# GIN mean square as a quadratic form, split features, and written-out first and last iterations

### What is the reference?

```python
def gin(x, adjacency, epsilon, W1, b1, rms_weight, W2, b2):      # H = 512
    agg = epsilon * x + einsum('bnm,bmd->bnd', adjacency, x)
    h = einsum('bnd,dh->bnh', agg, W1) + b1
    var = mean(square(h), axis=-1, keepdims=True)
    h = silu(h * rsqrt(var + 1e-6) * rms_weight)
    return einsum('bnh,hd->bnd', h, W2) + b2

def attention(feats, adj_mat, fc_w, fc_b, q_w, q_b, k_w, k_b, fp_w, fp_b):   # 8 heads
    feat_proj = (feats @ fc_w + fc_b).reshape(bs, n, HEADS, dim).transpose(0, 2, 1, 3)
    logits = (feat_proj @ q_w + q_b) + swapaxes(feat_proj @ k_w + k_b, -1, -2)
    masked = leaky_relu(logits + (1.0 - adj_mat[:, None]) * -1e9, 0.01)
    out = softmax(masked, axis=-1) @ feat_proj
    return sigmoid(out.transpose(0, 2, 1, 3).reshape(bs, n, HEADS * dim) @ fp_w + fp_b + feats)
```

### Which lines change?

The mean square of the GIN hidden values is no longer summed over 512 squares; with z the aggregated features it is z'(W1 W1')z + 2 (W1 b1)'z + b1'b1, where the 128 x 128 matrix `gram`, `gram_lin` and `rms_bias` are prepared once. The RMS scale and the RMS weight go into the evacuation of the hidden values, which moves from ScalarE to VectorE; the clamp stays on VectorE, in two double-width pieces. The head features take three products in the type float32r (high x high, high x low, low x high) instead of one in fp32. Selector rows (`key_rows`) are filled on ScalarE instead of GpSimd. Loads are ordered and awaited by need, part of them issued from ScalarE's queue. Every engine has an own sequence for the first three and the last three iterations, and another order in the iterations between.

```diff
-            def sum_squares(t, n):                                   # GpSimd
-                a, b = ((0, 1), (2, 3), (0, 2))[n]
...
-                pool.tensor_tensor(sq[:, a, :], sq[:, a, :], sq[:, b, :], ALU.add)\
-                    .then_inc(l_sum.semaphore, 1)
-            def rms_scale(t, b):
-                pool.wait_ge(l_rms.semaphore, l_rms.at(t))
-                pool.tensor_tensor(hid[:, b, :], hid[:, b, :], rms_b[:, :], ALU.mult).then_inc(l_g.semaphore, 1)
-            def prepare_rows():
...
-                for q in range(2):
-                    for h in range(HEADS):
-                        for c in range(R):
-                            last = pool.tensor_scalar(key_rows[q][:, h, c * P:(c + 1) * P], ones[0:QROWS, :],
-                                                      select[:, 2 + HEADS + h:3 + HEADS + h], 1.0, ALU.mult, ALU.mult)
+            def prepare_rows(q):                                     # ScalarE
+                act.wait_ge(p_load, 16 * 9)
+                act.wait_ge(p_pool, 4)
+                for h in range(HEADS):
+                    last = act.activation(key_rows[q][:, h, :].rearrange("p (r n) -> p r n", r=R),
+                                          ones[0:QROWS, :].unsqueeze(1).to_broadcast([QROWS, R, P]), ACT.Identity,
+                                          bias=select[:, 2 + HEADS + h:3 + HEADS + h], scale=0.0)
+                last.then_inc(p_rows, 1)
-            def hid_evac(t, b):
-                act.wait_ge(l_hid_ps.semaphore, l_hid_ps.at(t, b + 1))
-                act.activation(hid[:, b, :], ps_l[b % 2][:, :], ACT.Identity, bias=b1_sb[:, b:b + 1])\
-                    .then_inc(l_hid.semaphore, 1)
-            def square(t, b):
-                act.wait_ge(l_hid.semaphore, l_hid.at(t, b + 1))
-                act.activation(sq[:, b, :], hid[:, b, :], ACT.Square).then_inc(l_sq.semaphore, 1)
+            def features_high(t):
+                act.wait_ge(l_tr.semaphore, l_tr.at(t))
+                act.activation(ht_high[:, :], ps_l[0][:, :], ACT.Relu)
-            def silu_clamp(t, b):                                    # VectorE
-                dve.wait_ge(l_g.semaphore, l_g.at(t, b + 1))
-                dve.tensor_scalar(sq[:, b, :], hid[:, b, :], rmsw_sb[:, b:b + 1], FLOOR, ALU.mult, ALU.max)\
-                    .then_inc(l_cl.semaphore, 1)
+            def square_terms(t):
+                dve.wait_ge(l_kz_ps.semaphore, l_kz_ps.at(t))
+                dve.scalar_tensor_tensor(out=zq[:, :], in0=ps_l[0][:, :], scalar=gram_lin[:, 0:1], in1=zt[:, :],
+                                         op0=ALU.add, op1=ALU.mult).then_inc(l_zq.semaphore, 1)
+            def silu_clamp(t, i):
+                dve.wait_ge(l_hid.semaphore, l_hid.at(t, 2 * i + 2))
+                dve.tensor_scalar(sq[:, 2 * i:2 * i + 2, :], hid[:, 2 * i:2 * i + 2, :], FLOOR, None,
+                                  ALU.max).then_inc(l_cl.semaphore, 1)
+            def hid_evac(t, b):
+                dve.wait_ge(l_hid_ps.semaphore, l_hid_ps.at(t, b + 1))
+                if b == 0:
+                    dve.wait_ge(l_rms.semaphore, l_rms.at(t))
+                dve.scalar_tensor_tensor(out=hid[:, b, :], in0=ps_l[b % 2][:, :], scalar=b1_scaled[:, b:b + 1],
+                                         in1=rms_b[:, :], op0=ALU.add, op1=ALU.mult).then_inc(l_hid.semaphore, 1)
+            def features_low(t):
+                dve.wait_ge(l_ht.semaphore, l_ht.at(t))
+                dve.scalar_tensor_tensor(out=ht_low[:, :], in0=ps_l[0][:, :], scalar=0.0,
+                                         in1=ht_high[:, :].bitcast(fp32), op0=ALU.max, op1=ALU.subtract)\
+                    .then_inc(l_low.semaphore, 1)
+            def quadratic(t):                                        # TensorE
+                pe.wait_ge(l_zt.semaphore, l_zt.at(t))
+                mm(ps_l[0][:, :], gram[:, :], zt[:, :]).then_inc(l_kz_ps.semaphore, 1)
+            def squares_sum(t):
+                pe.wait_ge(l_zq.semaphore, l_zq.at(t))
+                mm(ps_l[1][:, :], ones[:, :], zq[:, :]).then_inc(l_ss_ps.semaphore, 1)
-                mm(ps_l[k % 2][:, :], ht_l[:, rows], w_heads[:, cols])\
+                mm(ps_l[k % 2][:, :], ht_high[:, rows], w_high[:, cols], stop=False)
+                mm(ps_l[k % 2][:, :], ht_high[:, rows], w_low[:, cols], start=False, stop=False)
+                mm(ps_l[k % 2][:, :], ht_low[:, rows], w_high[:, cols], start=False)\
                     .then_inc(l_g_ps.semaphore, 1)
-            for t in range(PAIRS + 3):
-                body(t, t % 2, t)
+            opening()
+            for t in range(3, PAIRS):
+                body(t, t % 2)
+            closing()
```

More of the change, by code:

```diff
@@ L344, in keys @@
             def keys(pair, q):
+                if pair == 0:
+                    sp.wait_ge(p_rows, 2)
                 sp.wait_ge(l_cols.semaphore, l_cols.at(pair))
@@ L350, in keys, with opening, body, closing @@
                         .then_inc(l_rows.semaphore, 16)
[L352 to L359, removed]
+            def opening():
+                load_adj(1, 1)
+                load_adj(2, 0)
+                load_x(1)
+                load_x(2)
+                keys(0, 0)
+                load_x(3)
+                load_adj(3, 1)
+            def body(t, p):
+                keys(t - 2, p)
+                store(t - 3, 0)
+                if t + 1 < PAIRS:
                     load_x(t + 1)
+                store(t - 3, 1)
+                if t + 1 < PAIRS:
                     load_adj(t + 1, 1 - p)
[L362 to L366, removed]
+            def closing():
+                keys(PAIRS - 2, 0)
+                keys(PAIRS - 1, 1)
+                store(PAIRS - 3, 0)
+                store(PAIRS - 3, 1)
+                store(PAIRS - 2, 0)
+                store(PAIRS - 2, 1)
+                store(PAIRS - 1, 0)
+                store(PAIRS - 1, 1)
+            iterations(opening, body, closing)
             for g in range(2):
@@ L533, in _, with opening @@
-            iterations(pool, body)
+            def opening():
+                mask(0, 0)
+                mix_up(0)
+                residual0(0, 0)
+                residual1(0, 0)
+                residual_bias(0, 0)
+                diagonal(0, 0)
+                mix_up(1)
+                residual0(1, 1)
+                mask(1, 1)
+                silu_block(0, 0)
+                silu_block(0, 1)
+                silu_block(0, 2)
+                silu_block(0, 3)
+                diagonal(1, 1)
+                residual1(1, 1)
+                residual_bias(1, 1)
+                mix_up(2)
+                residual0(2, 0)
+                normalise(0, 0)
+                normalise(0, 1)
+                normalise(0, 2)
+                silu_block(1, 0)
+                silu_block(1, 1)
+                silu_block(1, 2)
+                silu_block(1, 3)
+                normalise(0, 3)
+                diagonal(2, 0)
+                residual1(2, 0)
@@ L834, in _, with opening @@
-            iterations(act, body)
+            def opening():
+                adj_evac(0, 0, 0)
+                rstd_e(0, 1)
+                adj_evac(0, 0, 1)
+                row_sums(0, 0)
+                relu_t0(0)
+                degree_roots(0)
+                prepare_rows(0)
+                prepare_rows(1)
+                gate_sigmoid(0)
+                elu_exp(0)
+                rstd_e(0, 2)
+                rstd_e(0, 3)
+                rstd_e(1, 1)
+                adj_evac(1, 1, 0)
+                softplus(0)
+                adj_evac(1, 1, 1)
+                row_sums(1, 1)
+                degree_roots(1)
+                relu_t0(1)
+                rstd_l(0, 1)
+                gate_sigmoid(1)
+                zt_evac(0)
+                elu_exp(1)
+                rms(0)
+                rstd_e(1, 2)
+                silu_exp(0, 0)
+                rstd_e(1, 3)
+                silu_exp(0, 1)
+                silu_ln(0, 0)
+                silu_ln(0, 1)
+                silu_sig(0, 0)
+                rstd_e(2, 1)
+                silu_sig(0, 1)
+                softplus(1)
+                adj_evac(2, 0, 0)
+                rstd_l(0, 2)
+                adj_evac(2, 0, 1)
+                row_sums(2, 0)
+                relu_t0(2)
+                features_high(0)
+                degree_roots(2)
+                relu_t3(0)
+                rstd_l(1, 1)
+                cols_evac(0, 0)
+                g_evac(0, 0, 0)
+                g_evac(0, 0, 1)
+                gate_sigmoid(2)
+                g_evac(0, 0, 2)
+                g_evac(0, 0, 3)
+                g_evac(0, 0, 4)
+                g_evac(0, 0, 5)
+                g_evac(0, 0, 6)
+                elu_exp(2)
+                g_evac(0, 0, 7)
+                exp(0, 1, 0)
+                exp(0, 1, 1)
+                zt_evac(1)
+                exp(0, 0, 0)
+                exp(0, 0, 1)
+                rstd_e(2, 2)
+                exp(0, 2, 0)
```

(254 more changed lines are left out.)

1302 lines of the change are left out of this document (813 added, 489 removed).

### Where does the old version spend its time?

The page is one execution under the profiler, slowest core; times in us unless marked ns, Lnnn a source line. Parts: engine busy times, 40 slices in busy tenths (PEclk is TensorE's granted clock), DMA queues, the critical chain, the costliest instruction groups (busy, mean ns, idle before and its releaser), DMA issues.

```text
span 1080.2 us, 20272 instructions
## 1 busy us (share of the span) xinstructions
PE 946.1 (88%) x6012; PEld 736.7 (68%) x6012; DVE 882.2 (82%) x3486; ACT 865.5 (80%) x2385; POOL 802.2 (74%) x1145
## 2 busy tenths in 40 slices
PE   2764776989999999999899999999998999999897
PEld 1532545767786867677777778686776778686776
DVE  3546459989898989899898989898989989897773
ACT  2124447989898989899898989998998989889785
POOL 0124768788878788797888787888978887888765
PEclk9756688999999999999999999999999999999998
DMA  3000000010101010010101010100101010000000
GB/s 101 30 0 29 1 1 30 2 36 7 36 6 36 7 34 9 2 35 8 35 7 36 6 36 6 36 7 2 35 7 35 7 35 6 6 7 7 6 12 11
DMA packets 31849, 20.38 MB, mean 19 GB/s; under 512 B 4345, under 2 KB 31484, under 8 KB 31740
## 3 DMA queue, kind: packets, MB, share of 16 engines
q1 hardware_dynamic: 31740, 19.10, 6.1%
HBM read 14.50 MB, written 4.19 MB: 17 GB/s over the span
## 4 chain that ended last, share of the span: by engine, by line
DVE 38%; PE 31%; POOL 11%; ACT 9%; issue 9%; SPq 1%; DMA 1%; POOLq 0%; DVEq 0%; ACTq 0%
PE ps_e L1290 8%; PE ps_l L1290 8%; DVE S L1121 6%; PE ps_o L1486 6%; DVE S L1133 4%; DVE h_e L917 3%; PE ps_t L1471 3%; POOL S L475 2%; DVE xn_e L917 2%; POOL key_rows L465 2%; DVE sq L1057 2%; DVE st_e L906 2%; PE ps_s L1290 2%; POOL mix L413 2%; POOL mix L415 2%
## 5 line engine op out<-in xcount | busy, mean ns | idle before, releaser
L475 POOL TENSOR_SCALAR S<-S,rc 128x256 f32<-128x256 f32 x512 | 324.2, 650 | 0.0
L1486 PE MATMUL ps_o<-G,ET 128*128 128x128 f32 x2048 | 267.6, 280 | 3.3 <-ACT ET L678 2.2
L1486 PEld LDWEIGHTS ps_o<-G,ET 128*128 128x128 f32 x2048 | 249.5, 193 | 21.1 <-issue 10.4
L668 ACT ACTIVATE S<-S,nm 128x256 f32<-128x256 f32 x512 | 253.4, 498 | 2.7 <-DVE S L1133 2.7
L1121 DVE CUSTOM_DVE_ANT_0 S<-ps_s,M 128x256 f32<-128x256 f32 x512 | 190.3, 415 | 5.4 <-issue 5.1
L678 ACT ACTIVATE ET<-ps_t 128x512 f32<-128x512 f32 x256 | 146.6, 586 | 16.5 <-PE ps_o L1486 14.7
L1133 DVE SCALAR_TENSOR_TENSOR S<-S 128x1024 f32<-128x1024 f32 x128 | 158.5, 1239 | 0.0
L1471 PE MATMUL ps_t<-ident,S 128*128 128x128 f32 x1024 | 148.1, 277 | 11.2 <-POOL S L475 6.4
L1471 PEld LDWEIGHTS ps_t<-ident,S 128*128 128x128 f32 x1024 | 119.2, 143 | 32.4 <-issue 15.7
L1290 PE MATMUL ps_l<-w_heads,ht_l 128*128 128x512 f32 x256 | 130.1, 620 | 0.0
L443 POOL TENSOR_TENSOR hid<-hid,sq 128x512 f32<-128x512 f32 x64 | 80.1, 1286 | 40.4 <-ACT sq L641 40.4
(11 more groups left out here) (148 smaller groups left out, 1905.3 us busy)
## 6 DMA issues: line engine op xcount, KB each, us to landing
A<-in_adj_dram SPq DMA_DIRECT2D x16, 512.0 KB, 4.2
x_in<-in_x_dram SPq DMA_DIRECT2D x16, 256.0 KB, 2.7
out_dram<-res SPq DMA_DIRECT2D x32, 128.0 KB, 3.5
key_rows<-qk_cols SPq DMA_DIRECT2D x48, 8.0 KB
hid<-in_L_gnn_fc_w_dram SPq DMA_DIRECT2D x1, 512.0 KB
sq<-in_L_gnn_fp_w_dram SPq DMA_DIRECT2D x1, 512.0 KB
w_sb<-in_L_gnn_W_dram SPq DMA_DIRECT2D x2, 256.0 KB
w_proj<-in_L_gnn_theta_dram SPq DMA_DIRECT2D x1, 64.0 KB
```

The lines of the kernel that those rows point to most:

```text
L475: last = pool.tensor_scalar(row, row, rc[u % SB][:, k:k + 1], 1.0, ALU.mult, ALU.mult)
L668: ins = act.activation(row, row, ACT.Exp, bias=nm[u % SB][:, k:k + 1], scale=-1.0, accum_out=sm[u % SB][:, k:k + 1])
L1486: last = pe.matmul(ps_o[:, (HALVES * g + i) * D:(HALVES * g + i + 1) * D], ET[j][:, m, i * P:(i + 1) * P], G[q][:, HALVES * g + m, h, :], ...
```

### How fast was the old version?

| | us |
|---|---|
| time, median of 3 runs (1081.2 to 1082.11) | 1081.66 |
| the profiled execution, its own time | 1082.0 |
| the profiled execution, its span | 1080.2 |
| TensorE (PE) busy | 946.1 (88%) |
| VectorE (DVE) busy | 882.2 (82%) |
| ScalarE (ACT) busy | 865.5 (80%) |
| GpSimd (POOL) busy | 802.2 (74%) |
| TensorE clock granted, mean | 0.953 of full |

### What was expected?

The prediction took VectorE to bound each middle pair at about 57.3 us, with TensorE near 56, and expected 58.1 per pair. Sum: 1081.7 - 14 (middle) - 18 (selector rows) - 7 (loads, packing) - 10 (closing) = 1033 us, range 1003 to 1065.

### What happened to the run time?

Change in run time: -7.5%.

The changed kernel takes 1000.98 us (median of 4 runs, 998.33 to 1001.14) against 1081.76 us; the ratio is 0.9248, 95% interval 0.9232 to 0.9264.

What follows compares the result with a forecast made beforehand.

Steps and rivals of the forecast that it cites:

- The opening: Start of the kernel, before the middle pairs: selector rows moved to ScalarE save 18 us, ordered loads and tighter packing 7 more.
- the closing: Last iterations: an own sequence saves 10 us, since the drain still follows softmax and transposes.
- The 13 middle pairs: Iterations between opening and closing: 58.1 us per pair instead of 59.2, 13 x 1.1 = 14 us saved.
- VectorE's new work: Six added passes over 128x512 per pair, 0.69 us each, 4.1 us; joined clamps give back some 0.4.
- the lighter GpSimd: GpSimd, relieved of seven passes per pair, might cost VectorE less than the 57.3 us bound; no size given.
- 0.31 us per rounded product of 512 columns: TensorE's head features per pair: three products in the rounded type at the bf16 rate, 24 x 0.31 = 7.5 us.
- 8.1 us for the eight fp32 ones: TensorE's old head-features products: 1.02 us each, eight per pair, replaced so that TensorE stays near 56 us.
- The strongest way to slower: Middle pairs: VectorE keeps 5.6 us of waits atop 57.3, pair 62.9, kernel 1095 us; slower overall had chance 0.10.
- 18 for the rows: Opening: filling selector rows, 22.4 us on GpSimd's chain, costs a few us on ScalarE; 18 us gained.
- 7 for loads and packing: Opening: loads in order of need and steps packed tighter give 7 us more.

### Why was the prediction wrong?

**The forecast and the outcome.** The forecast was 1033 us, 1003 to 1065; the time is 1000.98 us, so the direction was right and the gain, 81 us instead of 49, was under-read. The opening was forecast to save 25 us and saved 27.0, the closing 10 and 7.1. The 13 middle pairs were forecast at 58.1 us each and take 55.65: 32 us, all of the miss. In VectorE's terms the forecast pair was 57.3 us of work and 0.8 of waits, and the measured one is 54.4 and 1.25. The work was mis-sized, not the waits.

**The step that failed.** I summed VectorE's new work onto its old busy time (53.6 + 4.1 - 0.4) and let it bound the pair at 57.3 us, "less whatever the lighter GpSimd, relieved of seven passes, stops costing it", and gave that no number. That step failed: the relief was put at nothing and is about 3 us per pair. The main cause of the measured outcome is that VectorE's own passes got shorter once GpSimd no longer ran the seven passes (three sums of squares, four scalings) beside them. With seven two-input passes of 128x512 put on GpSimd in the changed kernel at about those places, their output unused, VectorE's busy time rises by 3.35 us per pair to 57.75, the pair by 3.44 to 59.09 and the kernel from 1000.98 to 1048.51 us. So with such passes left there the middle would have gained next to nothing over the 59.25 of before. The six new passes of 4.4 us on VectorE were paid for the most part by passes of its own that got shorter. Taken out of the kernel before, the same seven passes lowered VectorE's busy time from 54.0 to 51.4 us. Not all of the relief is theirs: one group of normalising passes (`xn_l<-XH`) stayed at 457 ns with the seven left out, ran beside GpSimd's one-input scaling of `S`, and fell to 344 only in the changed kernel, whose order moved it elsewhere.

**It could have been read.** The profile of the kernel before has, on one engine, two lengths for one operation and shape (count, then busy us, mean ns):

```profile
L1057 DVE TENSOR_SCALAR sq<-hid,rmsw_sb 128x512 f32<-128x512 f32 x64 | 40.5, 672 | 2.4 <-POOL hid L439 2.4
L917 DVE TENSOR_SCALAR h_e<-X,mv_e,rs_e 128x128 f32<-128x128 f32 x64 | 39.9, 684 | 2.0 <-ACT rs_e L570 2.0
L917 DVE TENSOR_SCALAR xn_e<-x_in,mv_e,rs_e 128x128 f32<-128x128 f32 x64 | 17.6, 339 | 0.0
L968 DVE TENSOR_SCALAR elu<-mix 128x512 f32<-128x512 f32 x16 | 6.8, 427 | 43.7 <-POOL mix L415 43.7
```

The estimate from them, per pair: four `h_e` passes at 684 instead of 339 ns are 1.4 us too long, the other two stretched groups (453 and 483 ns) 1.0, and four clamps at 672 instead of 427 ns 1.0, in all 3.4. Then 57.3 - 3.4 = 53.9 us, near the 54.4 measured. It takes for granted that all of the stretch goes, which the rows before the change could not promise.

**The Trainium skill on this.** Its page "SBUF — State Buffer", section "Who interferes with whom", says that VectorE and GpSimd share one pair of SBUF ports, that `tensor_scalar` in a two-port mode can take it, and that a VectorE instruction outside those modes with at most one SBUF input doesn't contend. The rows agree: with the added GpSimd passes the SBUF-to-SBUF `tensor_scalar` passes went from 344 to 631 ns (`h_e`) and from 282 to 680 (`zf`), while the new evacuations, which take one input from PSUM, stayed at 738 and 732. The page also says that whoever issues first has the pair for its whole instruction, and that the other is blocked until then. Two places are near to that. In the kernel before, the `h_e` pass that began 0.09 us ahead of a GpSimd sum of 1.28 us took 1.45 us instead of 0.34 and ended 0.08 us after that sum. In the changed kernel, a GpSimd addition (`mix`) that began 0.14 us after a VectorE pass with two SBUF inputs took 2.21 us instead of 1.27, 0.94 more, while 1.07 of that pass were left. Which of two instructions issued first no row shows.

**TensorE was right for the pair, wrong in size.** The forecast took 0.31 us per rounded product of 512 columns and 8.1 us for the eight fp32 ones, and left TensorE near 56 us per pair. Measured are 54.1 us, with 0.23 to 0.24 us from start to start of rounded products without a break and 0.79 us for three in the mean. At 56 us TensorE would itself have held the pair above the 55.65 reached. With fp32 head features in the changed kernel TensorE was busy 55.1 of a 56.0 us pair and the kernel took 1007.05 us, 6 more: the rounded type accounts for 0.9 us of TensorE's busy time. Why its other products take some 2 us less than the sum had them stays open.

**The waits.** The strongest way to slower was that VectorE would keep its idle time of some 5.6 us per pair (5.3 over the 13 pairs); it kept 1.25. In what was tried, that needed work and order together. The new work in the old order of the middle iterations, with the transfers in their old order too, took 1111.09 us, VectorE idling 9.2 of 62.7 us in one pair at full clock; the old mean square in the new order took 1158.14 us, with TensorE's granted clock at 0.94 over the 13 pairs. Neither half is a gain by itself in the placing tried, so the 81 us can't be split between "work" and "order" by adding two numbers. What is shown is that this order had VectorE idle 1.25 us only with the new, shorter path (one product, one VectorE pass, one sum), and that GpSimd's passes decide whether VectorE then has 54.4 or 57.75 us to do. Whether another order could carry the old work is open.

**The opening.** The rows for selecting keys stood on the chain for 22.4 us on GpSimd. On ScalarE sixteen activations did them in 9.9 us beside other work, off the chain. The 27.0 us saved are near the forecast's 25, but its split into 18 for the rows and 7 for loads and packing was not tried. The sum had no term for the seven GpSimd passes here, and leaving them out of the kernel before shortened its opening by 8.5 us (185.9 to 177.4). So that the total fits may in part be luck.

### What carries over to other kernels?

Before adding passes to a busy VectorE, compare the mean time of like passes in the profile. Two lengths for one operation and shape are a hint that something beside it stretches one of them; look in the timeline at what GpSimd does there. If it is that, moving GpSimd's passes away, by giving the work elsewhere or by another order, buys VectorE time. A balance of busy times is then made with the unstretched lengths. Don't set a busy time against a distance from start to start: here this made a saving of 0.9 us look like 2.4. When steps move between engines, give them an order of their own: here the new work in the old order, and the old work in the new, were both slower than the start.

### What was not expected of the hardware?

- Seven GpSimd additions of 128x512 in fp32 (1040 ns each by the profile, 7.1 us) cost VectorE 3.35 us of busy time, nearly all of it in one-input passes from SBUF to SBUF. GpSimd's one-input scaling of `S` stretches them as well: 504 and 543 ns against 335 for the same `h_e` pass.
- At a granted clock of 1.00, float32r products of 512 columns start 0.23 to 0.24 us apart without a break; three take 0.79 us in the mean (0.69 to 0.99), where one fp32 product takes 0.90 from start to start. The split into three saved about a tenth here.
- GpSimd is stretched as well: its `mix<-mix,het` took 1267 ns in the kernel before, where VectorE sat waiting for it, and 2209 in the changed one, where it began inside a 1.21 us VectorE pass over `S` (521.97; the addition from 522.11).
- In the new work in the old order, the adjacency load queued behind a store that waited for GpSimd cost 48 us (1159.11 against 1111.09 with the loads ahead of the stores); the granted clock over the 13 pairs was 0.95 there and 0.98 here.
